# Output projection from float32r high and low parts, split on GpSimd, with epilogue and expert buffers moved

**Trace summary.** One profiled execution on the slowest core, in us unless ns is written; L12 is line 12 of the kernel. 1 busy time (PEld: TensorE's weight loads), 2 busy tenths in 40 slices (PEclk: granted clock), 3 DMA queues, 4 the chain that ended last, 5 costly groups with the idle time before them and its releaser, 6 DMA issues.

```text
span 627.2 us, 10368 instructions
## 1 busy us (share of the span) xinstructions
PE 587.5 (94%) x3348; PEld 277.8 (44%) x3349; DVE 459.8 (73%) x714; ACT 360.5 (57%) x482; POOL 156.0 (25%) x189
## 2 busy tenths in 40 slices
PE   6899998999999999999999999999999969499995
PEld 3344553333332522342443243252234358299995
DVE  2797996878888689869868888968996982513332
ACT  1345766666766477756556766647775336245661
POOL 1766874000000061103016102006210210502222
PEclk9999999999999999999999999999999989779999
DMA  8800999999300000005000002200000730423320
GB/s 261 284 2 6 360 376 376 376 375 376 113 1 18 18 1 18 13 7 217 1 17 17 0 17 81 70 0 0 0 0 0 253 100 2 145 75 93 95 77 23
DMA packets 37785, 66.82 MB, mean 107 GB/s; under 512 B 3093, under 2 KB 11510, under 8 KB 37624
## 3 DMA queue, kind: packets, MB, share of 16 engines
q1 hardware_dynamic: 32990, 57.76, 26.8%
q0 software_dynamic: 2384, 6.31, 2.7%
q10 hardware_dynamic: 2378, 2.34, 1.4%
HBM read 20.89 MB, written 43.28 MB: 102 GB/s over the span
## 4 chain that ended last, share of the span: by engine, by line
PE 69%; DVE 14%; POOL 6%; issue 6%; ACT 3%; ACTq 1%; DMA 1%; DVEq 0%; POOLq 0%
PE bank L838 22%; PE pairbank L824 17%; PE bank L1016 7%; PE pairbank L1025 6%; PE bank L856 3%; DVE region L1231 3%; DVE region L1236 3%; POOL region L522 3%; PE pairbank L782 2%; PE pairbank L783 2%; POOL rows L525 2%; ACT region L604 2%; PE bank L795 1%; PE bank L849 1%; PE bank L878 1%
## 5 line engine op out<-in xcount | busy, mean ns | idle before, releaser
L604 ACT ACTIVATE region<-pairbank,key_bias,sim_scale 128x1024 f32<-128x1024 f32 (+1 forms) x208 | 241.7, 1202 | 139.3 <-PE pairbank L824 123.4
L1231 DVE TENSOR_TENSOR region<-region 128x1024 f32<-128x1024 f32 (+1 forms) x176 | 219.9, 1249 | 34.2 <-ACT region L604 28.1
L838 PE MATMUL bank<-region,v 128*64 128x512 f32 (+1 forms) x832 | 201.9, 605 | 1.5 <-ACT region L604 1.4
L824 PE MATMUL pairbank<-q_now,kT 64*128 64x512 f16 (+1 forms) x1248 | 154.8, 378 | 4.8 <-ACT region L604 4.5
L824 PEld LDWEIGHTS pairbank<-q_now,kT 64*128 64x128 f16 (+1 forms) x1248 | 51.9, 95 | 126.6 <-ACT region L604 60.4
L838 PEld LDWEIGHTS bank<-region,v 128*64 128x64 f32 (+1 forms) x832 | 50.3, 136 | 105.0 <-issue 99.6
L1016 PE MATMUL bank<-region 128*128 128x128 f32 x368 | 50.2, 295 | 7.1 <-ACT region L674 3.6
L518 POOL TENSOR_TENSOR st_w<-st_w,minus_half 128x4 f32<-128x4 f32 x4 | 4.1, 1035 | 205.5 <-DVE st_w L1271 205.5
L1016 PEld LDWEIGHTS bank<-region 128*128 128x128 f32 x368 | 48.9, 209 | 9.3 <-ACT region L674 5.8
L1236 DVE RECIPROCAL region<-bank 128x512 f32<-128x512 f32 x15 | 50.2, 3350 | 0.0
L499 POOL TENSOR_TENSOR inv_norm<-norm_sq,minus_half 128x8 f32<-128x8 f32 x29 | 48.6, 1676 | 2.5 <-POOL norm_sq L496 0.2
(11 more groups left out here) (227 smaller groups left out, 620.6 us busy)
## 6 DMA issues: line engine op xcount, KB each, us to landing
tokens_by_expert<-empty_rows SPq DMA_DIRECT2D x8, 4369.0 KB, 33.8
region<-tokens_by_expert SPq DMA_DIRECT2D x18, 257.0 KB, 2.8
q_now<-q_later SPq DMA_DIRECT2D x12, 256.0 KB, 2.2
rows<-in_x SPq DMA_DIRECT2D x4, 512.0 KB, 10.2
w_first<-in_L_ffn_W SPq DMA_DIRECT2D x1, 2048.0 KB, 15.3
q_later<-in_L_ffn_W SPq DMA_DIRECT2D x1, 2048.0 KB, 7.6
kT<-in_L_ffn_W SPq DMA_DIRECT2D x2, 1024.0 KB, 7.2
region<-tokens_by_expert ACTq DMA_DIRECT2D x5, 257.0 KB, 3.2
```

The lines of the kernel that those rows point to most:

```text
L604: act.activation(probs[k % NP][0:r, :], pairbank[k % 2][0:r, :], ACT.Exp, bias=key_bias[0:r, kt:kt + 1], scale=sim_scale[0:r, :]).then_inc ...
L824: last = pe.matmul(pairbank[k % 2][0:r, i * QB:(i + 1) * QB], kT[channels, pair, of_key, kt * P:kt * P + r], q_now[channels, 2 * pair + of ...
L838: last = pe.matmul(bank[pair % 2][i * D:(i + 1) * D, :], v[0:r, kt, h * D:(h + 1) * D], probs[k % NP][0:r, i * QB:(i + 1) * QB], start=(kt ...
L1231: dve.tensor_tensor(acc[0:r, :], acc[0:r, :], probs[k % NP][0:r, :], ALU.add).then_inc(psum_added, 1)
```

**Starting point.**

| what | value |
|---|---|
| median of three runs | 627.73 us |
| the profiled execution, its own time | 629.1 us |
| the profiled execution, its span | 627.2 us |
| TensorE matmul busy | 587.5 us (94%) |
| VectorE busy | 459.8 us (73%) |
| ScalarE busy | 360.5 us (57%) |
| GpSimd busy | 156.0 us (25%) |
| mean granted clock | 0.983 |
| share of the chain that ended last: PE, DVE, POOL | 69%, 14%, 6% |

**Computes.**

```python
def attention(x, context, mask, g_norm, Wq, Wkv, null_kv, q_scale, k_scale, Wo, g_out):
    # x 1x2048x256, context 1x1601x192, 8 heads of 64
    x = stable_layernorm(x, g_norm)
    q = einsum('bnd,de->bne', x, Wq)
    k, v = split(einsum('bmd,de->bme', context, Wkv), 2, axis=-1)
    q, k, v = map(split_heads, (q, k, v))
    k, v = concatenate([null_kv[0], k]), concatenate([null_kv[1], v])      # 1602 keys
    q, k = l2norm(q) * q_scale, l2norm(k) * k_scale
    sim = where(m, einsum('bhid,bhjd->bhij', q, k) * 8.0, -max)
    out = einsum('bhij,bhjd->bhid', softmax(sim), v)
    out = out.transpose(0, 2, 1, 3).reshape(b, n, 512)
    out = einsum('bne,ed->bnd', out, Wo)                 # the output projection, Wo 512x256
    return stable_layernorm(out, g_out)

def experts(x, w_red, wg, W1, b1, W2, b2):               # 8 experts, hidden 512, one per token
    gates = softmax((x @ w_red) @ normalised(wg).T)
    score, idx = max(gates, axis=1), argmax(gates, axis=1)
    h = gelu(x @ W1[idx] + b1[idx], approximate=False)
    return (h @ W2[idx] + b2[idx]) * score

x = x + tanh(g_xattn[0]) * attention(layernorm(x), ...)
x = x + tanh(g_ffn[0]) * experts(layernorm(x), ...)
```

**Patch.** The result of `normalise` is now kept in float32 in one of two `rden` buffers. `split`, on GpSimd, writes its high part (a copy to float32r) and its low part (the rest). Wo is split in the same way once, and each float32 product becomes three float32r products: high by high, high by low, low by high. For the last pair of the last block ScalarE writes the high part and VectorE the low part, in halves; the two copies stand in ScalarE's stream ahead of the waits for the expert stage. The epilogue's buffers go to memory of used queries, the expert stage's `hT` and `fin` to memory of `rows`, one weight load of 1 MB moves from the middle of the kernel to the end of the last block's scores, and two go to other buffers.

```diff
--- before.py
+++ after.py
@@ -92,14 +93,14 @@
         slot_tile_no = sb("slot_tile_no", [P, SLOT_TILES])
         iota_i = sb("iota_i", [P, 96 + E * FULL_BEFORE], I32)
         full_edges = sb("full_edges", [P, E, FULL_BEFORE])
-        empty_rows = sb("empty_rows", [P, ROW])
 
         rows = sb("rows", [P, NT, ROW])
         xn2 = rows[:, :, 0:C]
         xr = rows[:, :, C:2 * C]
         gate = rows[:, :, 2 * C]
-        wo = sb("wo", [P, PAIRS, C])
+        wo_high = sb("wo_high", [P, PAIRS, C], F32R)
+        wo_low = sb("wo_low", [P, PAIRS, C], F32R)
         gout = sb("gout", [P, C])
         b1t = sb("b1t", [P, E * HC])
         wgate = sb("wgate", [P, CH, E])
@@ -115,7 +116,7 @@
         v = sb("v", [P, KT, INNER])
 
-        REGION_COLS = 10752
+        REGION_COLS = 7168
         region = sb("region", [P, REGION_COLS])
         used = [0]
 
@@ -153,19 +154,24 @@
         NP = 4
         probs = [part(2 * QB) for _ in range(NP)]
         psums = [part(2 * QB) for _ in range(2)]
-        attnT = [part(QB) for _ in range(PAIRS)]
-        rden = part(QB)
-        yt = part(TQ * C).rearrange("p (t c) -> p t c", t=TQ)
+        rden = [part(QB) for _ in range(2)]
+        attn_high = [sb(f"attn_high{i}", [P, QB], F32R)[:, :] for i in range(PAIRS)]
+        attn_low = [sb(f"attn_low{i}", [P, QB], F32R)[:, :] for i in range(PAIRS)]
+        yt = qflat[:, 0:TQ * C].rearrange("p (t c) -> p t c", t=TQ)
         xn2_now = yt
-        x2T = [part(2 * C) for _ in range(2)]
+        x2T = [qflat[:, (TQ + 2 * i) * C:(TQ + 2 * i + 2) * C] for i in range(2)]
+        wo = rows[:, 0:PAIRS, 0:C]
+        assert 2 * TQ * C == BLOCK_COLS
 
         used[0] = 0
         XB = 6
         w1_now = [part(CH * HID).rearrange("p (c n) -> p c n", c=CH) for _ in range(2)]
         xsT = [part(C) for _ in range(2)]
         xs = [part(ROW) for _ in range(XB)]
-        hT = [part(HID) for _ in range(2)]
-        fin = [part(C) for _ in range(XB)]
+        rows_flat = rows[:, :, :].rearrange("p t c -> p (t c)")
+        hT = [rows_flat[:, i * HID:(i + 1) * HID] for i in range(2)]
+        fin = [rows_flat[:, 2 * HID + i * C:2 * HID + (i + 1) * C] for i in range(XB)]
+        assert 2 * HID + XB * C <= (NT - TQ) * ROW
 
         norm_sq = [sb(f"norm_sq{i}", [P, H]) for i in range(2)]
         inv_norm = [sb(f"inv_norm{i}", [P, H]) for i in range(2)]
@@ -203,10 +209,11 @@
         W1_COLS, W2_COLS = E * HID, E * C
         assert CH == 2 and HC == 4 and W1_COLS == 2 * BLOCK_COLS and W2_COLS == BLOCK_COLS and NQB == 4
         w1_first = sb("w1_first", [P, W1_COLS])
-        w2_second = sb("w2_second", [P, W2_COLS])
-        w1 = [w1_first[:, :], qflat[:, 0:W1_COLS]]
-        w2 = [qflat[:, 2 * BLOCK_COLS:3 * BLOCK_COLS], w2_second[:, :],
+        w2_first = sb("w2_first", [P, W2_COLS])
+        w1 = [w1_first[:, :], qflat[:, BLOCK_COLS:3 * BLOCK_COLS]]
+        w2 = [w2_first[:, :], q_now[:, :, :].rearrange("p a b -> p (a b)").bitcast(F32),
               kflat[:, 0:W2_COLS], kflat[:, W2_COLS:2 * W2_COLS]]
+        empty_rows = w2_first[:, 0:ROW]
         b2bc = kflat[:, 2 * W2_COLS:3 * W2_COLS]
 
@@ -273,6 +280,7 @@
             sem(n) for n in ("ep_stats", "ep_rstd", "ep_factor", "ep_scaled", "x1_ready", "ep2_stats", "ep2_rstd",
                              "ep2_factor", "xn2_ready"))
 
+        attn_split, wo_split, last_high = sem("attn_split"), sem("wo_split"), sem("last_high")
         x2_turned, x2T_ready, logits_done, logit_centred, logit_exp, onehot_ready, ranks_done, routed = (
             sem(n) for n in ("x2_turned", "x2T_ready", "logits_done", "logit_centred", "logit_exp",
                              "onehot_ready", "ranks_done", "routed"))
@@ -361,7 +369,7 @@
             for q in range(NQB):
                 sp.dma_start(xr[:, q * TQ:(q + 1) * TQ, :], x_tiles[:, q * TQ:(q + 1) * TQ, :]).then_inc(in_x[q], 16)
             sp.dma_start(wq, Wq.rearrange("(c p) n -> p c n", p=P)).then_inc(in_wq, 16)
-            sp.dma_start(wo[:, :, :], Wo.rearrange("(r p) n -> p r n", p=P)).then_inc(in_wo, 16)
+            sp.dma_start(wo, Wo.rearrange("(r p) n -> p r n", p=P)).then_inc(in_wo, 16)
 
             def load_w1(c):
                 sp.dma_start(w1[c].rearrange("p (e n) -> p e n", e=E),
@@ -372,7 +380,6 @@
                              W2[:, c * P:(c + 1) * P, :].rearrange("e p n -> p e n")).then_inc(in_w2, 16)
 
             load_w1(0)
-            load_w2(1)
 
             sp.wait_ge(v_kept, KT)
             sp.dma_start(v[TAIL - 1:TAIL, KT - 1, :].rearrange("a (h d) -> a h d", h=H),
@@ -393,13 +400,14 @@
                     for pair in range(PAIRS):
                         sp.wait_ge(q_in[pair], (q + 1) * 16)
                 if q == 1:
+                    sp.wait_ge(filled, 16 * (E + 1))
+                    load_w2(0)
+                if q == 2:
                     load_w1(1)
-                if q == 2:
-                    load_w2(0)
 
             sp.wait_ge(scores_ready, NQB * STEPS)
-            for c in range(2, HC):
+            for c in range(1, HC):
                 load_w2(c)
             sp.dma_start(b2bc, b2.rearrange("e c -> (e c)").rearrange("(a n) -> a n", a=1).to_broadcast([P, E * C])
                          ).then_inc(in_b2, 16)
@@ -510,10 +518,25 @@
                     link(pool.tensor_scalar(wg_ss[:, :], wg_ss[:, :], WG_FLOOR_SQ, None, ALU.max))
                     pool.tensor_tensor(wg_ss[:, :], wg_ss[:, :], minus_half[0:E, 0:1], ALU.pow).then_inc(s_const, 1)
 
+            pool.wait_ge(in_wo, 16)
+            link(pool.tensor_copy(wo_high[:, :, :], wo))
+            pool.tensor_tensor(wo_low[:, :, :], wo, wo_high[:, :, :].bitcast(F32), ALU.subtract).then_inc(wo_split, 1)
             pool.wait_ge(in_gout, 16)
 
+            def split(blk, pair):
+                pool.wait_ge(attn_ready, blk * PAIRS + pair + 3)
+                if blk >= 1:
+                    pool.wait_ge(y_ready, blk * TQ)
+                link(pool.tensor_copy(attn_high[pair], rden[pair % 2]))
+                pool.tensor_tensor(attn_low[pair], rden[pair % 2], attn_high[pair].bitcast(F32), ALU.subtract
+                                   ).then_inc(attn_split, 1)
+
+            for pair in range(PAIRS - 1):
+                split(0, pair)
             for it in range(NQB):
 
+                if it < NQB - 1:
+                    split(it, PAIRS - 1)
                 pool.wait_ge(ep_stats, it + 1)
                 pool.tensor_tensor(st_w[:, 0:TQ], st_w[:, 0:TQ], minus_half[:, 0:TQ], ALU.pow).then_inc(ep_rstd, 1)
                 for j in range(TQ if it < NQB - 1 else 0):
@@ -525,11 +548,15 @@
                     pool.tensor_tensor(xt, xt, yt[:, j, :], ALU.add).then_inc(x1_ready, 1)
                 pool.wait_ge(ep2_stats, it + 1)
                 pool.tensor_tensor(st_d[:, 0:TQ], st_d[:, 0:TQ], minus_half[:, 0:TQ], ALU.pow).then_inc(ep2_rstd, 1)
+                if it < NQB - 1:
+                    split(it + 1, 0)
 
                 pool.wait_ge(xn2_ready, it * 2 + 2)
                 for j in range(TQ):
                     last = pool.tensor_copy(of_tile(xn2, it, j), xn2_now[:, j, :])
                 link(last)
+                if it < NQB - 1:
+                    split(it + 1, 1)
                 pool.wait_ge(routed, it + 1)
                 if it == 0:
                     pool.wait_ge(filled, 16 * (E + 1))
@@ -537,7 +564,8 @@
                     pool.indirect_dma_start(rows_dram, bass.IndirectOffsetOnAxis(of_tiles(slot_i, it * TQ + j, 1), 0),
                                             of_tile(rows, it, j), None, bounds_check=E * REGION - 1
                                             ).then_inc(scattered, 16)
-
+                if it < NQB - 1:
+                    split(it + 1, 2)
 
             def send(j, b):
                 pool.wait_ge(fin_ready, j + 3)
@@ -606,6 +634,8 @@
 
             def scale_outputs(blk, tiles):
+                for pair in range(PAIRS):
+                    act.wait_ge(q_in[pair], 16)
                 act.wait_ge(ep_factor, blk + 1)
                 for j in tiles:
                     act.activation(yt[:, j, :], projected_out(j), ACT.Identity, bias=st_b[:, j:j + 1],
@@ -692,6 +722,10 @@
                 if not isinstance(j, int) or j + 2 < SLOT_TILES:
                     take_w1(j + 2, b)
 
+            for half in range(2):
+                c = slice(half * QB // 2, (half + 1) * QB // 2)
+                act.wait_ge(attn_ready, NQB * PAIRS + 2 + half)
+                act.activation(attn_high[PAIRS - 1][:, c], rden[(PAIRS - 1) % 2][:, c], ACT.Copy).then_inc(last_high, 1)
             act.wait_ge(in_w1, 16 * CH)
             act.wait_ge(pv_done, NQB * STEPS + NP)
             act.wait_ge(psum_added, NQB * STEPS + NP)
@@ -850,11 +884,16 @@
                                      psums[pair % 2][:, i * QB:(i + 1) * QB], start=True, stop=True)
                 last.then_inc(den_ready, 1)
 
+            def project_pair(out, pair, j, first, closing):
+                c = slice(j * P, (j + 1) * P)
```

(42 more changed lines are left out.)

**Effect.** New time over old: 1.0122, so slower.

The changed kernel takes 636.25 us (median of six runs, 633.34 to 637.45) against 627.73 us before: a ratio of 1.0122 with a 95% interval of 1.0098 to 1.0147. It is slower by about 1.2%. The profiled execution took 633.47 us, with a span of 631.7 us; it is one of the two quickest of the six, and the profiled execution of the kernel before, 629.1 us, was slower than its median. So the two profiles are 4.4 us apart and show less than the whole loss. The ratio with its interval is not exactly the quotient of the two medians, which is 1.0136.

What follows compares the result with a forecast made beforehand. The prediction took TensorE to bound the attention blocks. It summed 627.7 - 5.6 (projection) + 0.9 (waiting for GpSimd's split) + 4.6 (later expert loads) = 627.6 us, with a range of 622.5 to 633.0 us.

Steps and rivals of the forecast that it cites:

- a cheaper projection: Projection in three attention blocks: 48 one-pass float32r products take 5.3 to 5.8 us against 7.4 us, saving about 5.6 us in all.
- waiting for GpSimd: Before each projection: split parts ready near 307.4 us, projection start 308.06 us; 0.3 us of waiting allowed per block, 0.9 us in all.
- the tail: End of attention: ScalarE's two high-part copies stand before the issues of expert loads, delaying them 4.6 us, counted whole.
- the forecast's first premise: Attention blocks: TensorE bounds them, 94% busy, with the chain of waits through its instructions where the projection stands.
- The way to a slower kernel: Projection: float32r products limited by weight loads or more than one pass, 0.15 us each, no block saving; about 633 us.
- the way to a faster one: End of attention: the late start of the expert loads is partly absorbed; about 624 us.

**Why the prediction was wrong.**

The forecast was 627.6 us and no change: 5.6 us gained by a cheaper projection, 4.6 us lost at the end of attention, 0.9 us lost by waiting for GpSimd. The kernel takes 636.25 us.

**The main cause, in two parts.** GpSimd's splits lengthen VectorE's additions where these set the pace, and ScalarE's two copies hold back the loads of the expert stage. With GpSimd's splits cut to 8 of 512 columns the kernel took 628.2 us. With ScalarE's two copies taken from ahead of the expert loads it took 630.6 us. With both it took 623.3 us, below the 627.73 us before the change. In ratios to the kernel before, the splits cost 1.16%, 7.3 us, and the tail 0.74%, 4.6 us, each known to some 2 us, and they outweigh what the quicker projection gives.

**The step that failed: GpSimd's work was priced only as something that TensorE may wait for.** I allowed 0.3 us for a block for parts that come late. They came late in none of the three blocks: in the middle one they are ready at 307.49 us, and the projection starts at 308.09 us as soon as TensorE is free. (The forecast had them ready near 307.4 us, in part by luck: it took the copy at 1.3 us and the subtraction at 2.8 us, and they took 1.54 and 2.13 us.) What I left out is that GpSimd's instructions slow VectorE's. The additions of the probabilities, which read two operands from SBUF, went from a mean of 1260 to 1381 ns; beside a subtraction of 2.12 us one of them took 2.19 us in place of 1.24 us. VectorE has idle time on average, at 73% busy before the change, but twice in each block it is behind, and there the chain of waits runs through its additions (in the changed kernel from 240 and 287 us, from 343 and 390 us, and from 446 and 492 us). So the forecast's first premise, that TensorE bounds the attention blocks, held where the projection stands and not in the whole block. From the first block's logits to the end of attention the splits cost 4.2 + 1.1 us. Ahead of that stretch the two traces, with and without the splits, differ by 0.4 us; the rest of the 7.3 us is not located and is within what two medians are known to. Of the 4.2 us, some 0.6 us is likely TensorE's clock, told of below: with ScalarE's copies moved to VectorE, the same splits and no fall of the clock in these blocks, they were 3.6 us.

The trace of the kernel before already held the signs. Its chain went through GpSimd's part of the epilogue and VectorE around 230 us,

```profile
225.96 1.41 POOL region L522
...
238.47 3.36 DVE region L1236
...
243.75 1.20 DVE region L1231
```

and beside GpSimd's part of the epilogue an addition took up to 1.69 us, against a median of 1.23 us (here in ns, lowest, median and highest of 176):

```profile
L1231 DVE TENSOR_TENSOR region<-region x176: 1212/1225/1685, 108.9 to 497.4; 128x1024 f32<-128x1024 f32 x160, 66x1024 f32<-66x1024 f32 x16
```

The Trainium skill, page "SBUF — State Buffer", section "Who interferes with whom", says that a VectorE instruction with two SBUF inputs contends with a GpSimd instruction that reads SBUF, that the port pair which the two share is an exclusive lock, and that a VectorE instruction with at most one SBUF input, outside the modes that use two ports, does not contend. The trace agrees on the first two: beside each subtraction of 512 columns that ran from 180 us on, the addition that began in its course took 2.1 to 2.2 us. One began at 291.25 us, the subtraction ended at 292.34 us, and 1.1 us of waiting and 1.24 us of its own make 2.3 us, near the 2.19 us measured. On the third it says little: the reciprocals, which read PSUM, stay at 3350 ns (3349 before), but none of them ran beside a split.

**The term that was too large: the projection.** I put the saving at 1.6 to 2.1 us for a block, from products of 0.11 to 0.12 us. They do take 0.12 us each, the price read from the float16 scores, with their weight loads hidden. But a pair of tiles takes 3.05 us and not 2.7 to 2.9 us, as the first product costs 0.3 us, and it was 3.65 us in the chain before. The saving is 1.2 us for a block, confirmed by putting the float32 product back in the kernel without the two costs: two blocks grew by 2.5 us. So the term is 3.7 us and not 5.6 us.

**The step that held: the tail.** The forecast had the issues of the expert loads 4.6 us later, because ScalarE's copies wait for VectorE's last division, and all of it counted. From the tile rows to the first issue the traces show 1.3 us before and 5.65 us after, 4.35 us more, and moving the copies to VectorE gave back 4.6 us of the run time by the ratios and 5.6 us by the medians.

**The sum as it came out.** From the first block's logits to the first product of the expert stage it was 203.40 + 39.58 = 242.98 us and is 204.99 + 45.04 = 250.03 us, 7.05 us more: 2.5 us gained on two projections, 4.2 us lost to splits in these blocks, 1.1 us to those of the last, and 4.1 to 4.3 us in the tail. Outside these stretches the changed kernel's trace is shorter, by 0.4 us ahead of them and by 2.2 us in the expert stage, which leaves the 4.5 us between the two spans. The 2.2 us are no gain of the change that a run has shown: between 540 and 560 us of the two traces the granted clock was 0.57 before and 0.83 in the changed kernel. With the measured terms in place of the forecast ones the sum is 627.7 - 3.7 + 7.3 + 4.6 = 635.9 us, near the median of 636.25 us; the two costs in it come from ratios. The way to a slower kernel that I named, float32r products of 0.15 us, did not come about, nor did the way to a faster one, a late start of the expert loads that is partly absorbed.

**What to carry to other kernels.**

Work given to an idle GpSimd is not free when VectorE reads two operands from SBUF at the same time: price it as time added to VectorE, and look for the stretch where the chain runs through VectorE, not at its mean load. Before an instruction is put into an engine's stream, look at what stands behind it there; here two copies of 0.42 us, which waited for another engine, delayed transfers that had been ready to go by 4.35 us, and with the copies on VectorE the transfers went out 1.33 us after the tile rows, as before. A kernel in which the faster product gains 3.7 us has no room for two such costs.

**What the runs showed of the hardware that I had not expected.**

A short stall of TensorE can cost more than its length. In the changed kernel TensorE was busy for 8.25 of the 10 us before 245 us (9.11 us in the kernel before), and when it went on, the mean granted clock was 0.68 in the next 5 us: a part of them at the lower of its two levels (1.2 and 2.4 GHz, 0.5 and 1.0 in these numbers). The windows of the changed kernel (start and end, length, busy time and instructions of PE, PEld, DVE, ACT and POOL, granted clock, DMA share, GB/s):

```profile
235.00:245.00 10.00, 8.25 (x54) 2.44 (x52) 9.93 (x8) 4.80 (x5) 5.69 (x3) 0.99 0.08 28
245.00:250.00 5.00, 5.00 (x24) 1.27 (x20) 4.90 (x5) 4.68 (x7) 0.35 (x1) 0.68 0.00 0
```

In its chain of waits the products behind the stall then take 3.26 us in place of 1.87 us, and six score products 1.07 us in place of 0.82 us:

```profile
244.38 1.07 PE pairbank L858 x6
245.45 3.26 PE bank L872 x8
```

The same stall does not always do that. With ScalarE's two copies moved to VectorE, and the same splits, TensorE was nearly as idle in the first of these windows and the clock stayed up:

```profile
235.00:245.00 10.00, 8.37 (x52) 2.36 (x48) 9.82 (x13) 5.48 (x5) 5.68 (x3) 1.00 0.08 28
245.00:250.00 5.00, 4.05 (x26) 1.12 (x26) 4.90 (x5) 4.00 (x7) 0.00 (x0) 1.00 0.00 0
```

In the changed kernel itself TensorE was busy for only 7.42 of the 10 us from 445 us, and the clock stayed at 1.00 there. Up to the third block's logits such falls showed in the profiled executions of the changed kernel and of the one with whole copies and cut subtractions, and in none of the others. The six runs of the changed kernel lie 4.1 us apart, those of the kernel before 2.4 us. That the clock makes much of such a spread is likely: of ten executions with whole copies and cut subtractions the two with the highest mean clock, 0.988, took 628.2 and 628.5 us, and the two with the lowest, 0.967, took 633.5 and 633.9 us. The six of the changed kernel have 0.970 to 0.980, 21 of the kernel before 0.978 to 0.986. By that slope, 0.0035 between the middle values is worth about 1 us, an estimate, so the clock can be a part of the loss and not the most of it.

The second point is the size of a fixed cost: GpSimd's subtraction of 8 columns has a mean of 1195 ns beside 2128 ns for 512 columns, and its copy of 8 columns 904 ns beside 1536 ns. With 64 times fewer columns these GpSimd instructions still took 56 and 59% of their time, and yet most of the additions' delay was gone (a mean of 1279 ns, against 1381 ns with the splits and 1260 ns before the change). The trace with nearly no splits fits the lock told of above: the short subtraction ends at 244.28 us, at the end of the one addition beside which it starts, and three additions take 3.74 us, 1.25 us each.

```profile
242.99 3.74 DVE L1271 TENSOR_TENSOR region<-region 128x1024 f32<-128x1024 f32 x3
243.09 1.19 POOL L533 TENSOR_TENSOR attn_low<-region,attn_high 128x8 fp32r<-128x8 f32 x1
```

By this reading, what counts is how long a GpSimd instruction still runs when VectorE's next addition begins.
